# DIN interest kernel: row fetches on two queues from a byte-offset list, and VectorE in place of ScalarE

## The diff under test

- The ids of the tiles fetched row by row are laid out on the host as one list per position (`row_ids`), lane by lane. Ahead of the loop the whole list is clamped, multiplied by 256 and stored in DRAM as byte offsets (`byte_ids`); in the loop each position's list is loaded from there.
- Six tiles per position are fetched so, 384 rows by SyncE and 384 by ScalarE; GpSimd gathers 122. Ids are loaded into registers 32 at a time, not 16. The source address is a byte offset into a flat view of the table.
- ScalarE fetches rows of the next position between the sigmoids of this one. Its other work in the loop moves to VectorE: the copies of the transposed chunks, the affine step of the gate (now 1024 wide, in PSUM), the bias of the second layer and of the score. The square root is replaced by a bit guess and three Newton steps on VectorE.

Declarations, semaphores and the first lines of setup are left out of the diff.

```diff
-SP_GROUP = 16
-SP_TILES = 2
+ROW_TILES = (6, 6)
+GROUP = 32
 LOOKAHEAD = 2
-def din_kernel(nc, ids, emb, au_W1, au_b1, au_a1, au_W2, au_b2, au_a2, au_W3, au_b3,
+NEWTON = 3
+ROOT_GUESS = 0x5F3759DF
...
+        table_bytes = masked_emb.bitcast(U8).rearrange("v b -> (v b)")
+        ROW = 4 * D
+        byte_ids = nc.dram_tensor("byte_ids", tuple(row_ids.shape), I32, kind="Internal").ap()
...
+            sp.wait_ge(list_ready, 1)
+            sp.dma_start(byte_ids.rearrange("s n -> (s n)").rearrange("(p k) -> p k", p=P), id_list
+                         ).then_inc(list_stored, 16)
+            sp.wait_ge(list_stored, 16)
+            sp.dma_start(sp_ids[:, 0, :], byte_ids[0:1, 0:LIST_HALF]).then_inc(sp_ids_loaded[0], 16)
             sp.wait_ge(table_ready, 32)
-            with sp.Fori(0, S // 2) as i:
+            with nc.Fori(0, S // 2, engines=[mybir.EngineType.SP], hint_back_edge=True) as i:
                 for par in range(2):
                     s = 2 * i + par
+                    sp.dma_start(sp_ids[:, 1 - par, :], byte_ids[bass.ds(s + 1, 1), 0:LIST_HALF]
+                                 ).then_inc(sp_ids_loaded[1 - par], 16)
                     sp.wait_ge(ids_ready, s + 1)
                     sp.dma_start(ids_raw[:, par, :], ids[s + LOOKAHEAD]).then_inc(ids_loaded[par], 16)
-                    with nc.allow_non_contiguous_dma(reason="one id in a partition"):
-                        sp.dma_start(sp_ids[:, par, :], ids_ok[:, par, SP_TILE:TILES]
-                                     ).then_inc(sp_ids_ready[par], 16)
                     sp.wait_ge(rows_free, s + 1)
-                    sp.wait_ge(sp_ids_ready[par], 16 * i + 16)
+                    sp.wait_ge(sp_ids_loaded[par], 16 * i + 16)
                     sp.sem_inc(sp_begun, 1)
-                    for g in range(SP_GROUPS):
-                        _, row_ids = nc.values_load_multi_w_load_instructions(
-                            sp_ids[0:1, par, g * SP_GROUP:(g + 1) * SP_GROUP],
-                            engines=[mybir.EngineType.SP], min_val=0, max_val=V - 1,
+                    for g in range(GROUPS[par]):
+                        _, starts = nc.values_load_multi_w_load_instructions(
+                            sp_ids[0:1, par, g * GROUP:(g + 1) * GROUP],
+                            engines=[mybir.EngineType.SP], min_val=0, max_val=(V - 1) * ROW,
                             skip_runtime_bounds_check_because="VectorE clamps every id to the table")
-                        for n, row_id in enumerate(row_ids):
-                            lane, t = divmod(g * SP_GROUP + n, SP_TILES)
-                            sp.dma_start(rows[lane:lane + 1, par, SP_TILE + t, :],
-                                         masked_emb[bass.ds(row_id, 1), :]).then_inc(sp_gathered[par][g], 16)
+                        for n, start in enumerate(starts):
+                            lane, t = divmod(g * GROUP + n, ROW_TILES[par])
+                            sp.dma_start(rows[lane:lane + 1, par, POOL_TILES[par] + t, :].bitcast(U8),
+                                         table_bytes[bass.ds(start, ROW)].rearrange("(a b) -> a b", a=1)
+                                         ).then_inc(sp_gathered[par][g], 16)
...
-                    for t in range(SP_TILE):
+                    for t in range(POOL_TILES[par]):
...
-            def step(i, par):
...
+            def sigmoid(n, s, w, z):
+                half = slice(w * WIDE, (w + 1) * WIDE)
+                act.activation((turned if w % 2 == 0 else z1_ps)[:, :, :].rearrange("p k c -> p (k c)"),
+                               z[:, half], ACT.Sigmoid, bias=shift[:, n:n + 1], scale=rstd[:, n:n + 1]
+                               ).then_inc(sigmoid_done[n], 1)
+            def sigmoids1_early(s):
+                act.wait_ge(shift_ready[0], s + 1)
+                sigmoid(0, s, 0, z1)
+                sigmoid(0, s, 1, z1)
+            def sigmoids1_late(s):
+                for w in (2, 3):
+                    act.wait_ge(h_ready[0], s * K1 + 2 * (w - 1))
+                    sigmoid(0, s, w, z1)
+            def sigmoids2(s):
+                act.wait_ge(shift_ready[1], s + 1)
+                sigmoid(1, s, 0, z2)
+                sigmoid(1, s, 1, z2)
+            def fetch_list(s, par, count):
+                act.wait_ge(rows_free, s + 1)
+                act.wait_ge(act_ids_loaded[par], 16 * count)
+                act.sem_inc(act_begun, 1)
+            def fetch(par, groups):
+                for g in groups:
+                    _, starts = nc.values_load_multi_w_load_instructions(
+                        act_ids[0:1, par, g * GROUP:(g + 1) * GROUP],
+                        engines=[mybir.EngineType.Activation], min_val=0, max_val=(V - 1) * ROW,
+                        skip_runtime_bounds_check_because="VectorE clamps every id to the table")
+                    for n, start in enumerate(starts):
+                        lane, t = divmod(HALF[par] + g * GROUP + n, ROW_TILES[par])
+                        act.dma_start(rows[lane:lane + 1, par, POOL_TILES[par] + t, :].bitcast(U8),
+                                      table_bytes[bass.ds(start, ROW)].rearrange("(a b) -> a b", a=1)
+                                      ).then_inc(act_gathered[par][g], 16)
+            def step(s, par, count, another):
+                if another:
+                    act.dma_start(act_ids[:, par, :], byte_ids[bass.ds(s + 2, 1), LIST_HALF:2 * LIST_HALF]
+                                  ).then_inc(act_ids_loaded[par], 16)
+                fetch_list(s + 1, 1 - par, count)
+                fetch(1 - par, range(0, 1))
+                sigmoids1_early(s)
+                fetch(1 - par, range(1, 2))
+                sigmoids1_late(s)
+                fetch(1 - par, range(2, 4))
+                sigmoids2(s)
+                fetch(1 - par, range(4, GROUPS[1 - par]))
+            for s in range(2):
+                act.dma_start(act_ids[:, s, :], byte_ids[s:s + 1, LIST_HALF:2 * LIST_HALF]
+                              ).then_inc(act_ids_loaded[s], 16)
+            act.wait_ge(table_ready, 32)
+            fetch_list(0, 0, 1)
+            fetch(0, range(GROUPS[0]))
+            with nc.Fori(0, S // 2 - 1, engines=[mybir.EngineType.Activation], hint_back_edge=True) as i:
+                step(2 * i, 0, i + 1, True)
+                step(2 * i + 1, 1, i + 2, True)
+            step(S - 2, 0, S // 2, False)
+            for sigmoids in (sigmoids1_early, sigmoids1_late, sigmoids2):
+                sigmoids(S - 1)
...
+            clamp(id_list, id_list).then_inc(list_clamped, 1)
+            dve.wait_ge(list_clamped, 1)
+            dve.tensor_scalar(id_list, id_list, ROW, None, ALU.mult).then_inc(list_ready, 1)
...
-                    dve.wait_ge(chunk_copied, s * CHUNKS + c + 1)
+                    dve.wait_ge(chunk_turned, s * CHUNKS + c + 1)
                     if c >= RING:
                         dve.wait_ge(chunk_projected, s * CHUNKS + c - RING + 1)
+                    dve.tensor_copy(featT[:, c % RING, :], turned[:, c % 2, :]).then_inc(chunk_copied, 1)
...
+                def inverse_root(n, s):
+                    x, minus_half, y = var_eps[:, n:n + 1], minus_half_var[:, n:n + 1], rstd[:, n:n + 1]
+                    bits, work = root_bits[:, n:n + 1], root_work[:, n:n + 1]
+                    done = s * (2 + 2 * NEWTON)
+                    dve.tensor_scalar(minus_half, var_ps[n], -0.5 * UNBIAS, -0.5 * EPS, ALU.mult, ALU.add)
+                    dve.tensor_scalar(x, var_ps[n], UNBIAS, EPS, ALU.mult, ALU.add).then_inc(std_ready[n], 1)
+                    dve.wait_ge(std_ready[n], s + 1)
+                    dve.tensor_scalar(bits, x.bitcast(I32), 1, None, ALU.arith_shift_right).then_inc(root_step[n], 1)
+                    dve.wait_ge(root_step[n], done + 1)
+                    dve.tensor_scalar(y.bitcast(I32), bits, -1, ROOT_GUESS, ALU.mult, ALU.add
+                                      ).then_inc(root_step[n], 1)
+                    for k in range(NEWTON):
+                        dve.wait_ge(root_step[n], done + 2 + 2 * k)
+                        dve.scalar_tensor_tensor(work, y, y, minus_half, ALU.mult, ALU.mult
+                                                 ).then_inc(root_step[n], 1)
+                        dve.wait_ge(root_step[n], done + 3 + 2 * k)
+                        last = dve.scalar_tensor_tensor(y, work, 1.5, y, ALU.add, ALU.mult)
+                        last.then_inc(root_step[n] if k < NEWTON - 1 else rstd_ready[n], 1)
+                    dve.sem_inc(root_step[n], 1)
...
-                    for k in range(width // COLS):
-                        q = slice(k * COLS, (k + 1) * COLS)
-                        dve.wait_ge(gate_ready[n], s * (width // COLS) + k + 1)
-                        dve.tensor_tensor(gate[:, q], turned[:, k % 2, :], z[:, q], ALU.mult
-                                          ).then_inc(h_ready[n], 1)
+                    count = width // WIDE
```

(87 more changed lines are left out.)

## The computation

```python
def dice(x, alpha):
    norm = (x - x.mean(axis=0)) / jnp.sqrt(x.var(axis=0, ddof=1) + EPS)
    p = jax.nn.sigmoid(norm)
    return alpha * x * (1.0 - p) + x * p
behaviors = x[:, :-1]
mask = (behaviors > 0).astype(jnp.float32)[..., None]
query = emb[x[:, -1]]                       # emb: 100001 x 64 float32
ub = emb[behaviors] * mask
q = jnp.broadcast_to(query[:, None, :], ub.shape)
feat = jnp.concatenate([q, ub, q - ub, q * ub], axis=-1)
h = dice(feat @ au_W1 + au_b1, au_a1)       # 256 -> 32
h = dice(h @ au_W2 + au_b2, au_a2)          # 32 -> 16
score = h @ au_W3 + au_b3                   # 16 -> 1
interest = (ub * score * mask).sum(axis=1)
comb = jnp.concatenate([interest, query], axis=-1)
m = jax.nn.relu(comb @ mlp_W1 + mlp_b1)
m = jax.nn.relu(m @ mlp_W2 + mlp_b2)
out = jax.nn.sigmoid((m @ mlp_W3 + mlp_b3)[:, 0])
```

## The kernel as it stood

| what | value |
|---|---|
| time, median of 2 runs | 31757.81 us (31757.72 to 31757.89) |
| the profiled execution | 31754.68 us, its span 31752.8 us |
| GpSimd (POOL) busy | 23897.9 us, 75% |
| TensorE (PE) busy | 15158.0 us, 48% |
| VectorE (DVE) busy | 10835.3 us, 34% |
| ScalarE (ACT) busy | 6887.0 us, 22% |
| DMA | 896.86 MB, mean 28 GB/s |

### Its profile

How to read it: one execution, slowest core, us unless ns; L and a number is a source line. 1 busy time by engine, 2 the same in 40 slices (tenths; PEclk the granted TensorE clock), 3 DMA queues, 4 the chain that set the end, 5 groups by cost and what they waited for, 6 DMA issues and landing times.

```text
span 31752.8 us, 315438 instructions
## 1 busy us (share of the span) xinstructions
PE 15158.0 (48%) x37184; PEld 6131.5 (19%) x37184; DVE 10835.3 (34%) x18224; ACT 6887.0 (22%) x9166; POOL 23897.9 (75%) x25332
## 2 busy tenths in 40 slices
PE   4444444444444444444444444444444444444445
PEld 1111112111111111111111111111111111111112
DVE  2333333333333333333333333333333333333333
ACT  1222222222222222222222222222222222222222
POOL 7777777777777777777777777777777777777776
PEclk7666666666666666666666666666666666666666
DMA  2111111111111111111111111111111111111111
GB/s 60 28 28 28 28 28 28 28 28 28 27 28 28 28 28 28 28 28 28 28 28 28 28 28 28 28 28 28 28 28 27 28 28 28 28 28 28 27 28 23
DMA packets 976280, 896.86 MB, mean 28 GB/s; under 512 B 542626, under 2 KB 569122, under 8 KB 974370
## 3 DMA queue, kind: packets, MB, share of 16 engines
q0 software_dynamic: 810496, 831.57, 13.9%
q1 hardware_dynamic: 163856, 27.27, 0.5%
q10 hardware_dynamic: 418, 25.60, 0.2%
HBM read 882.32 MB, written 25.67 MB: 29 GB/s over the span
## 4 chain that ended last, share of the span: by engine, by line
POOL 75%; issue 25%; PE 0%; POOLq 0%; ACT 0%; DVE 0%; DMA 0%; DVEq 0%; ACTq 0%
POOL rows L284 75%; POOL interest L273 0%; PE score_ps L407 0%; PE stat_ps L400 0%; PE z_ps L392 0%; PE z_ps L394 0%; POOLq L278 0%; PE turned L296 0%; POOLq L282 0%; PE score_ps L379 0%; ACT turned L472 0%; PE z_ps L368 0%; POOLq L280 0%; DMA rows<-masked_emb,ids_ok 0%; PE z_ps L334 0%
## 5 line engine op out<-in xcount | busy, mean ns | idle before, releaser
L284 POOL DMA_INDIRECT rows<-masked_emb,ids_ok x25200 | 23776.8, 944 | 7683.8 <-issue 7683.8
L562 DVE TENSOR_TENSOR prodT<-turned,queryT 128x512 f32<-128x512 f32 x3200 | 2193.6, 691 | 16023.7 <-ACT featT L446 16023.7
L296 PE MATMUL turned<-ident,rows 128*128 128x128 f32 x12800 | 3044.4, 386 | 8985.3 <-DMA rows<-masked_emb,ids_ok 8847.8
L446 ACT ACTIVATE featT<-turned 128x512 f32<-128x512 f32 x3200 | 1900.2, 597 | 21529.5 <-PE turned L296 21528.4
L336 PE MATMUL z_ps<-prodT,wparts 128*64 128x512 f32 x6400 | 4505.7, 827 | 3601.1 <-DVE prodT L562 3601.1
L334 PE MATMUL z_ps<-featT,w_row 128*64 128x512 f32 x6400 | 5093.2, 929 | 56.8 <-ACT featT L446 56.8
L296 PEld LDWEIGHTS turned<-ident,rows 128*128 128x128 f32 x12800 | 2052.0, 196 | 12395.8 <-DMA rows<-masked_emb,ids_ok 10867.0
L624 DVE TENSOR_TENSOR z_ps<-rows,score_ps 128x512 f32<-128x512 f32 x3200 | 2207.2, 695 | 1128.7 <-ACT score_ps L483 1031.7
L336 PEld LDWEIGHTS z_ps<-prodT,wparts 128*64 128x64 f32 x6400 | 1203.6, 196 | 6677.4 <-DVE prodT L562 4025.6
L368 PE MATMUL z_ps<-gate,w 128*64 128x512 f32 x3200 | 1601.9, 980 | 1586.3 <-DVE gate L591 1086.0
L615 DVE TENSOR_TENSOR interest<-interest,z_ps 128x512 f32<-128x512 f32 x3200 | 2164.3, 682 | 0.0
(11 more groups left out here) (57 smaller groups left out, 4434.5 us busy)
## 6 DMA issues: line engine op xcount, KB each, us to landing
rows<-masked_emb SPq DMA_DIRECT2D x51200, 0.2 KB
rows<-masked_emb,ids_ok POOLq DMA_INDIRECT x25200, 2.4
masked_emb<-emb ACTq DMA_DIRECT2D x1, 25000.0 KB
ids_raw<-ids SPq DMA_DIRECT2D x202, 64.0 KB
sp_ids<-ids_ok SPq DMA_DIRECT2D x200, 1.0 KB
interest<-emb,query_ids POOLq DMA_INDIRECT x128
same<-same SPq DMA_DIRECT2D x2, 64.0 KB
b<-au_b SPq DMA_DIRECT2D x8, 0.1 KB
```

The lines of the kernel that those rows point to most:

```text
L284: pool.indirect_dma_start(rows[:, par, t, :], None, masked_emb, bass.IndirectOffsetOnAxis(ids_ok[:, par, t:t + 1], 0)).then_inc(gathered[p ...
L296: last = pe.transpose(turned[:, c % 2, r * P:(r + 1) * P], src[:, 2 * r:2 * r + 2, :].rearrange("p t d -> p (t d)"), ident[:, :])
L446: act.activation(featT[:, c % RING, :], turned[:, c % 2, :], ACT.Copy).then_inc(chunk_copied, 1)
L562: dve.tensor_tensor(prodT[:, c % RING, :], turned[:, c % 2, :], queryT[:, c * COLS:(c + 1) * COLS], ALU.mult).then_inc(chunk_times_query, 1)
```

## A guess before measuring

GpSimd was taken as the bound: four fewer gathers per position take 999 us off 31,758, giving 30,759, plus 40 us for list and tail; likeliest 30,800 us, range 30,700 to 32,000.

## Measured

Slower: a run takes 3.9% more time than it did.

The changed kernel takes 32997.12 us (32993.39 to 33000.86) against 31757.81 us: 1.0391 times as long, 95% interval 1.0366 to 1.0416. It is slower by 3.9%, and outside the range of the prediction.

What follows compares the result with a forecast made beforehand.

Steps and rivals of the forecast that it cites:

- GpSimd's share: GpSimd's gathers in the loop: four fewer per position, 122 x 1.249 = 152.3 us, saving 999 us if GpSimd stays the bound.
- Issue: SyncE's row queue: 0.376 us per row including the id load, 144 us for 384 rows, so it fits under GpSimd.
- Dropping the register arithmetic: Row queues: listed byte offsets should remove the register arithmetic, 37 + 43 ns per row, leaving 0.339 us without the load.
- of the same length for 32 ids: Id load on the row queues: 32 ids load in the time of 16, 1.185 us, or 0.037 us per row.
- Most of the sigmoids: ScalarE's queue: six sigmoids of 1.23 us add 7.4 us, unless its sequencer runs ahead of them.
- the 145 to 157 us forecast for it: ScalarE's queue per position, with sigmoids and waiting: near the bound, so the kernel could take up to 31,700 us.
- perhaps a few us of waiting for the shift: ScalarE's queue: waiting for the shift adds perhaps a few us, within its 145 to 157 us.
- Two queues issuing at once could also lengthen the 225 ns: Row queues: simultaneous issue could lengthen the 225 ns instruction; no size; slower by over 2% had 0.22 overall.
- the byte form keeping all three instructions: Row queues: all three instructions stay, 175 us on SyncE, more on ScalarE, 35,300 us; slower by over 2% 0.22 overall.
- VectorE's larger share under the gathers: VectorE, busy 34%, takes ScalarE's copies and gate passes; a few us behind the last gather, with the next position's gathers running.

## Review

### Why the prediction was wrong: the rows were priced by their issue, not by their landing

The main cause: a position needs 768 single-row DMAs from two queues, and once a backlog exists, as it does here beside GpSimd's gathers, they land at 4.70 per us, so a position takes 163.4 us, more than the 157.3 us before. Landing means here that the row is in and the waiting engine can go on; the lag is the time from a DMA's issue to the end of its packet. Taking out gathers from GpSimd saved its 5.0 us per position and made something else the bound.

- **GpSimd's share: right, but off the path.** The prediction took 122 x 1.249 = 152.3 us. The gathers still cost 943 ns and 0.305 us each. But GpSimd then waits 11.3 us per position (2207.0 us over 196 waits) for its buffer. With five tiles by rows, where GpSimd is the bound, the same rule gives 123 x 1.249 = 153.6 us, and the kernel took 31017.6 us, 2.3% less than before.
- **Issue: near, with one term mis-sized.** The prediction took 0.376 us per row, 144 us for 384. A group of 32 rows took 12.63 us, 0.395 per row, 151.6 us. Dropping the register arithmetic was right (0.324 us per row without the load; 0.339 was forecast). A load "of the same length for 32 ids" was not: 2.25 us where 1.185 was taken, 12.8 us more per position. Most of the sigmoids did run under the following load, as had been allowed for. With hardly a wait ScalarE's queue takes 154.5 us per position, measured with 106 of the 122 gathers left out (31230.62 us). That is within the 145 to 157 us forecast for it, and about 430 us above the 30,800 us forecast for the kernel.
- **The step that failed: "perhaps a few us of waiting for the shift".** This was the prediction's term for ScalarE's queue standing until VectorE has the scale and shift of the first sigmoids, and it had no landing time in it. It was 10.7 to 11.4 us, since the last row landed 12.9 us after its issue and another 11.6 us of last chunk and statistics followed, of which the one group of rows issued ahead, with its load, covered 13.1 us. With 106 gathers left out the last row lands in about 1.9 us, by the same measure, and hardly anything is waited for. The difference between the two kernels is 163.4 - 154.5 = 8.9 us per position, 32,997 - 31,231 = 1,766 us. The trace before showed a lag of 0.9 us, but for one queue alone, so it could not show what two do.
- **It is a rate and not an order.** With a second group of rows issued ahead of the first sigmoids, 12.6 us that should have covered the wait, a position still took 163.35 us and the kernel 32964.88 us; the landing of the last row went from 12.9 to 22.6 us. The rows were issued sooner and landed no sooner.
- **It takes three parties to start.** SyncE alone with 384 rows beside 125 gathers: lag 0.86 us, 31516.28 us. Both queues beside 16 gathers: 0.86 to 0.89 us. Both queues beside 122 gathers: 4 to 10 us. But the gathers do not hold the rate down moment by moment: in the kernel with the second group ahead, where the lag is never under 13 us, the rows landed at 4.70 per us in GpSimd's pauses and at 4.71 beside its gathers. And it counts DMAs, not bytes: with 128 bytes of each row the kernel took 33012.29 us.
- **"Two queues issuing at once could also lengthen the 225 ns": did not happen.** The issuing instruction took 227 ns on SyncE and 214 on ScalarE. The contention was behind the instruction, where its duration does not show it. The other way to the slow side, the byte form keeping all three instructions, did not happen either, though the kernel did come out slower, as it would have then.
- **VectorE's larger share under the gathers: right only where GpSimd is the bound.** It is busy for 47% of the span, up from 34%, and with four or five tiles by rows the time per position is that of the gathers alone. At six tiles the 11.6 us from the last landing to the shift, most of them on TensorE and VectorE, stand on the path.

The Trainium skill, page "DMA: Bandwidth & Descriptors", section "Why a DMA increments its semaphore by 16 and not by 1", says that a DMA issued from SyncE or ScalarE runs on the lowest-numbered k of the core's 16 DMA engines, where k is the largest number up to 16 that divides the slowest dimension, among those longer than one, of both its patterns. In this trace each row DMA left one packet of 256 bytes and one of 4, and each gather 16 of 2048 bytes and 16 of 4, which fits one engine to a row; by that section it would be the same engine for both queues. The measurements agree with that: two queues share a limit that one does not reach, and halving the bytes leaves it. They do not prove it, as no record here names the engine that carried a packet. What holds the rate at 4.70 per us stays open too, and so does what starts the backlog after some 30 us of overlap. The longer packets that come with it, 150 to 200 ns instead of 16, are not what sets the rate: with half rows they took 50 ns on average at the same rate.

### What to carry to other kernels

A DMA queue has two rates, that of its issue and that of its landing; price both, and take the landing from a trace in which the same queues run together. When a queue of small DMAs also has to wait for what those DMAs feed, landing lag comes back as idle issue, and issuing earlier only lengthens the lag. When moving work off a bound engine, stop where the receivers still have pauses: five tiles by rows took 31017.6 us, four 31266.98, six 32997.12.

### What the runs showed of the hardware

- Row DMAs of 256 bytes from two queues, beside eight gathers of 128 rows per 10 us, landed 0.9 us after their issue for about the first 30 us of overlap, and then fell behind: 4.69 to 4.70 landed per us for 5.0 issued, with packets of 150 to 200 ns instead of 16. When SyncE issued no rows for 31 us, ScalarE's lag fell from 8.3 to 0.9 us in about 20 us, and SyncE began again at 0.9 us and 15 ns.
- With a backlog of over 13 us on both queues, the rows landed at 4.70 per us in the pauses of the gathers too.
- Without most of the gathers, 4.97 rows per us (768 in 154.5 us) landed with a steady lag of 0.9 us.
- A register load of 16 ids took 1.23 us (median), one of 32 took 2.12 us on SyncE and 2.25 us on ScalarE: larger groups save little, 77 ns per id against 66 and 70. The Trainium skill, page "Runtime: NRT & Kernel Launch", section "The ~15µs preamble/postamble breakdown", has a register load of a few words from HBM at about 1.3 us. The loads here read SBUF, so they are not the same thing; the one of 16 ids took about as long, the one of 32 longer.
